# A graph network's setup on one core: one block up to the count pass, tile counts first, node counts on ScalarE

### What does this kernel compute?

```python
h = jnp.maximum(_layernorm(x, axis=-1), 0.0)
x = x + gcn(h)     # two convolutions: deg = segment_sum(ones, dst) with self loops, msg = h[src]*dinv[src]*dinv[dst]
h = jnp.maximum(_layernorm(x, axis=-1), 0.0)
# layer 1: batch norm over all edges of edge_attr @ ee_w1 + ee_b1, then relu, @ ee_w2, summed by dst
e = jax.nn.relu(_bn(edge_attr @ ee_w1 + ee_b1, ee_g1, ee_bb1)) @ ee_w2 + ee_b2
h = h + jax.ops.segment_sum(e, dst, num_segments=N)
z = h + jax.ops.segment_sum(h[src], dst, num_segments=N)
z = jax.nn.relu(_bn(z @ mlp_w1 + mlp_b1, mlp_g1, mlp_bb1))
x = x + jax.nn.relu(_bn(z @ mlp_w2 + mlp_b2, mlp_g2, mlp_bb2))
```

### What does the change do?

The first three blocks become one. The narrow row is spread first; VectorE counts narrow, wide and unit tiles, and ScalarE counts the node tiles as sums of signs. The edge features' first 10 chunks are loaded ahead of the node features, and centred by VectorE (odd) and GpSimd (even); the row blocks, narrow first, come between chunk 9 and chunk 10, with four buffers of their own; chunks 10 to 19 are all centred by VectorE. The squares of the node features and their scaling with relu move to ScalarE, one window at a time, and the table is stored in five parts.

```diff
...
+                def load_features(n):
+                    sp.wait_ge(s_gram, n - FBUFS + 1)
+                    sp.dma_start(feat[n % FBUFS][:], attr_by_part[:, n]).then_inc(s_feat[n % FBUFS], 16)
+
+                sp.dma_start(last_int, A["dst_last"]).then_inc(s_const, 16)
+                sp.dma_start(tile_iota, A["tile_iota"]).then_inc(s_const, 16)
+                sp.dma_start(narrow_int, A["dst_last_narrow"]).then_inc(s_const, 16)
+                for n, t in (("step_iota", step_iota), ("node_id", node_id)):
+                    sp.dma_start(t[:], A[n]).then_inc(s_ids, 16)
                 for n in range(FBUFS):
                     sp.dma_start(feat[n][:], attr_by_part[:, n]).then_inc(s_feat[n], 16)
                 sp.dma_start(block_mask[:], A["block_mask"]).then_inc(s_mask, 16)
                 sp.dma_start(fold[:], A["fold"]).then_inc(s_mask, 16)
+                sp.wait_ge(s_ints, 1)
+                for t, n in ((dst_all, "dst"), (dst_next, "dst_next"), (src_all, "src")):
+                    sp.dma_start(t.bitcast(I32), A[n].rearrange("(p c) -> p c", p=WINDOW)).then_inc(s_dst, 16)
+                for n, t in (("ident", ident), ("node_iota", node_iota)):
+                    sp.dma_start(t[:], A[n]).then_inc(s_ident, 16)
+                for n in range(FBUFS, EARLY):
+                    load_features(n)
                 sp.dma_start(nodes[:], by_window(A["x"])).then_inc(s_x, 16)
-                for n in range(FBUFS, FCHUNKS):
-                    sp.wait_ge(s_gram, n - FBUFS + 1)
-                    sp.dma_start(feat[n % FBUFS][:], attr_by_part[:, n]).then_inc(s_feat[n % FBUFS], 16)
+                for n, t in (("next_node", next_node), ("general_shift", general_shift)):
+                    sp.dma_start(t[:], A[n]).then_inc(s_par, 16)
+                for k, n in enumerate(ROWS):
+                    sp.dma_start(rows[:, k, :], A[n].unsqueeze(0).broadcast_to([P, DIM])).then_inc(s_par, 16)
+                sp.dma_start(ew1[:], A["L1_gnn_ee_w1"]).then_inc(s_par, 16)
+                for k, n in enumerate(MATS):
+                    sp.dma_start(mats[:, k, :], A[n]).then_inc(s_par, 16)
+                for k, n in enumerate(COLPARS):
+                    sp.dma_start(cols[:, k:k + 1], A[n].unsqueeze(1)).then_inc(s_par, 16)
+                for n in range(EARLY, EARLY + FBUFS):
+                    load_features(n)
                 sp.wait_ge(s_wrow, 5)
...
+                for n in range(EARLY + FBUFS, FCHUNKS):
+                    load_features(n)
...
+                dve.wait_ge(s_ids, 32)
+                v.tensor_scalar(below[:], node_id[:], -0.5, None, ALU.add).then_inc(s_below, 1)
+                dve.wait_ge(s_feat[0], 16)
+                link(dve, v.tensor_reduce(pilot[:], feat[0][:].rearrange("p r f -> p f r"), AX.X, ALU.add))
+                v.tensor_scalar(pilot[:], pilot[:], 1.0 / (WINDOW * FROWS), None, ALU.mult).then_inc(s_gval, 1)
+                dve.wait_ge(s_gmat, 1)
+                v.tensor_copy(pilot[:], bank[0][0:WINDOW, 0:EDIM]).then_inc(s_gval, 1)
+                dve.wait_ge(s_gmat, 2)
+                link(dve, v.tensor_copy(mean_col[:, 0:1], bank[0][0:EDIM, 0:1]))
+
+                def count_tiles(table, x, into):
+
+                    link(dve, v.tensor_scalar(compared[:, 0:table.shape[1]], table, x, None, ALU.is_lt,
                                               ALU.add, accum_out=into))
 
-
-                for w in range(WINDOWS):
-                    count_tiles(last_all, WINDOW, node_id[:, w:w + 1], tile_of[:, w:w + 1])
-                    if w == 10:
-
-
-                        dve.wait_ge(s_feat[0], 16)
-                        link(dve, v.tensor_reduce(pilot[:], feat[0][:].rearrange("p r f -> p f r"), AX.X, ALU.add))
-                        v.tensor_scalar(pilot[:], pilot[:], 1.0 / (WINDOW * FROWS), None, ALU.mult).then_inc(s_gval, 1)
-                        dve.wait_ge(s_gmat, 1)
-                        v.tensor_copy(pilot[:], bank[0][0:WINDOW, 0:EDIM]).then_inc(s_gval, 1)
-                        dve.wait_ge(s_gmat, 2)
-                        link(dve, v.tensor_copy(mean_col[:, 0:1], bank[0][0:EDIM, 0:1]))
-                link(dve, v.tensor_scalar(tile_of[:], tile_of[:], float(TILES - 1), None, ALU.min))
-                v.tensor_copy(tile_of_int[:], tile_of[:]).then_inc(s_tiles, 1)
-
-                for j in range(WB):
-                    count_tiles(wide_all, P, step_iota[:, j:j + 1], t_wide[:, j:j + 1])
-                link(dve, v.tensor_scalar(t_wide[:], t_wide[:], float(TILES - 1), None, ALU.min))
-                link(dve, v.tensor_copy(wide_idx[:], t_wide[:]))
-                link(dve, v.tensor_tensor(w_wide[:], step_iota[:, 0:WB], t_wide[:], ALU.subtract))
-                link(dve, v.tensor_scalar(w_wide[:], w_wide[:], float(EWIN), None, ALU.mult))
-                v.tensor_scalar(wcol[:], w_wide[:], float((EWINS - 1) * EWIN), None, ALU.min).then_inc(s_wt, 1)
+                def center_features(n):
+                    dve.wait_ge(s_feat[n % FBUFS], 16 * (n // FBUFS + 1))
+                    v.tensor_tensor(feat[n % FBUFS][:], feat[n % FBUFS][:],
+                                    pilot[:].unsqueeze(1).broadcast_to([WINDOW, FROWS, EDIM]),
+                                    ALU.subtract).then_inc(s_cent[1], 1)
 
                 for j in range(CB):
-                    count_tiles(narrow_all, P, step_iota[:, j:j + 1], t_narrow[:, j:j + 1])
+                    count_tiles(narrow_all, step_iota[:, j:j + 1], t_narrow[:, j:j + 1])
...
+                for j in range(WB):
+                    count_tiles(wide_all, step_iota[:, j:j + 1], t_wide[:, j:j + 1])
...
-                    count_tiles(window_all, P, w_unit[:, j:j + 1], t_unit[:, j:j + 1])
+                    count_tiles(window_all, w_unit[:, j:j + 1], t_unit[:, j:j + 1])
...
+                dve.wait_ge(s_sign, WINDOWS)
+                link(dve, v.tensor_scalar(tile_of[:], signs[:], 0.5, TILES / 2, ALU.mult, ALU.add))
+                link(dve, v.tensor_scalar(tile_of[:], tile_of[:], float(TILES - 1), None, ALU.min))
+                v.tensor_copy(tile_of_int[:], tile_of[:]).then_inc(s_tiles, 1)
+
+
+                for n in range(1, EARLY, 2):
+                    center_features(n)
+                dve.wait_ge(s_dst, 48)
+                link(dve, v.tensor_tensor(dst_all, dst_all.bitcast(I32), dst_next.bitcast(I32), ALU.is_gt))
+                link(dve, v.tensor_scalar(src_all, src_all.bitcast(I32), float(FIRST_HALF), None, ALU.is_ge, ALU.add,
+                                          accum_out=col[0:WINDOW, 1:2]))
+                v.tensor_reduce(col[0:WINDOW, 0:1], dst_all, AX.X, ALU.add).then_inc(s_falls, 1)
+
+                dve.wait_ge(s_falls_all, 1)
+                v.tensor_scalar(flags[:, 0:1], bank[3][0:1, 0:1], 0.0, None, ALU.is_equal)
+                v.tensor_copy(halves[:, 1:2], bank[3][0:1, 1:2])
+                v.tensor_scalar(halves[:, 0:1], bank[3][0:1, 1:2], -1.0, float(EDGES), ALU.mult, ALU.add)
+
+                for n, (kind, j) in enumerate(blocks):
+                    b = n % RB
+                    whole_row, made = got_rows[:, b, :], made_rows[:, b, :]
+                    dve.wait_ge(s_got[b], 16 * (n // RB + 1))
+                    if n >= RB:
+                        dve.wait_ge(s_rowturn, n - RB + 1)
+                    if kind == "wide":
+
+                        v.tensor_scalar(made[:, 0:SUPER], whole_row, w_wide[:, j:j + 1], None,
+                                        ALU.subtract).then_inc(s_made, 1)
+                        continue
...
+                dve.wait_ge(s_x, 16)
+                link(dve, v.tensor_reduce(x_sums, nodes[:], AX.X, ALU.add))
+                v.tensor_scalar(x_sums, x_sums, -1.0 / DIM, None, ALU.mult).then_inc(s_xmean, 1)
+                for n in range(EARLY, FCHUNKS):
+                    center_features(n)
...
+                dve.wait_ge(s_square, WINDOWS)
+                rsqrt(dve, x_rstd, 1.0 / DIM)
...
+                def gram_chunk(n):
+                    if n < EARLY:
+                        pe.wait_ge(s_cent[n % 2], n // 2 + 1)
+                    else:
+                        pe.wait_ge(s_cent[1], n - EARLY // 2 + 1)
...
+                for n in range(EARLY):
+                    gram_chunk(n)
+                pe.wait_ge(s_falls, 1)
+                nc.tensor.matmul(bank[3][0:1, 0:2], ones[0:WINDOW, 0:1], col[0:WINDOW, 0:2], start=True,
+                                 stop=True).then_inc(s_falls_all, 1)
+                pe.wait_ge(s_ident, 32)
+                pe.wait_ge(s_wt, 2)
+                for n, (c, rows_used) in enumerate(((wcol, WB), (ccol, CB), (t_wide, WB), (w_unit, UB))):
+                    nc.tensor.transpose(bank[6][0:rows_used, n * P:(n + 1) * P], c[:], ident[:]).then_inc(s_wturn, 1)
+
+                for n, (kind, j) in enumerate(blocks):
+                    pe.wait_ge(s_made, n + 1)
+                    if n >= 2:
+                        pe.wait_ge(s_rowcopy, n - 1)
```

(165 more changed lines are left out.)

232 lines of the change are left out of this document (78 added, 154 removed).

### What did one profiled run look like?

The page is one execution under the profiler, slowest core; times in us unless marked ns, Lnnn a source line. Parts: engine busy times, 40 slices in busy tenths (PEclk is TensorE's granted clock), DMA queues, the critical chain, the costliest instruction groups (busy, mean ns, idle before and its releaser), DMA issues. The chain is left out here.

```text
span 3021.4 us, 49343 instructions
## 1 busy us (share of the span) xinstructions
PE 2090.9 (69%) x15249; PEld 1822.6 (60%) x15251; DVE 1507.1 (50%) x4011; ACT 1501.1 (50%) x1737; POOL 172.1 (6%) x98
## 2 busy tenths in 40 slices
PE   3841245555555556999999943999999922499961
PEld 1420133333333336999999943999999912499941
DVE  5974589999999982333333251333333056100001
ACT  0000101234566665666666723666666900599970
POOL 1584100000000000000000000000000010000000
PEclk9975589999999997999999976999999966799985
DMA  3321100011112224222222204222222220443303
GB/s 111 128 82 54 53 7 22 35 46 49 65 71 79 80 84 146 78 78 78 78 78 79 73 3 149 78 78 78 78 78 78 95 69 23 172 157 134 148 1 85
DMA packets 134266, 238.54 MB, mean 79 GB/s; under 512 B 24287, under 2 KB 109894, under 8 KB 127555
## 3 DMA queue, kind: packets, MB, share of 16 engines
q1 hardware_dynamic: 126580, 226.69, 21.5%
q0 software_dynamic: 7504, 9.47, 1.1%
HBM read 179.94 MB, written 56.06 MB: 78 GB/s over the span
## 5 line engine op out<-in xcount | busy, mean ns | idle before, releaser
L1264 PE MATMUL bank<-ring,parts 128*128 128x368 f32 x4998 | 909.3, 337 | 95.1 <-ACT ring L1187 75.3
L1264 PEld LDWEIGHTS bank<-ring,parts 128*128 128x128 f32 x4998 | 838.3, 190 | 124.6 <-issue 98.3
L1012 PE MATMUL bank<-hot_key,hot_low 128*128 128x400 bf16 x1968 | 405.0, 352 | 335.2 <-DVE hot_key L1031 285.4
L1031 DVE TENSOR_SCALAR hot_key<-key_iota,key_steps,worth_steps 128x400 bf16<-128x400 bf16 x1968 | 599.5, 379 | 0.0
L1187 ACT ACTIVATE ring<-raw 128x2208 fp32r<-128x2208 uint8 (+1 forms) x272 | 556.5, 2080 | 12.6 <-DMA raw<-counts 9.5
L1012 PEld LDWEIGHTS bank<-hot_key,hot_low 128*128 128x128 bf16 x1968 | 275.4, 145 | 465.3 <-issue 437.1
L1286 PEld LDWEIGHTS bank<-onehot,edge_msg 128*128 128x128 f32 x3520 | 427.0, 193 | 8.2 <-ACT edge_msg L1176 8.2
L1200 DVE TENSOR_TENSOR onehot<-node_iota,dst_steps 128x512 f32<-128x512 f32 x220 | 152.3, 692 | 555.0 <-PE bank L1286 554.9
L1286 PE MATMUL bank<-onehot,edge_msg 128*128 128x64 f32 x3520 | 421.2, 273 | 7.6 <-ACT edge_msg L1176 7.6
L1176 ACT ACTIVATE edge_msg<-bank 128x1024 f32<-128x1024 f32 x220 | 225.8, 1026 | 369.2 <-PE bank L1274 369.2
L960 ACT ACTIVATE staged<-bank 128x400 uint16<-128x400 f32 x391 | 196.2, 502 | 427.1 <-PE bank L1012 417.5
(11 more groups left out here) (215 smaller groups left out, 1129.3 us busy)
## 6 DMA issues: line engine op xcount, KB each, us to landing
raw<-counts SPq DMA_DIRECT2D x51, 2300.0 KB, 8.4
counts<-staged SPq DMA_DIRECT2D x97, 400.0 KB
attr_ring<-in_attr_tiles SPq DMA_DIRECT2D x880, 16.0 KB, 1.7
feat<-in_edge_attr SPq DMA_DIRECT2D x20, 625.0 KB
table<-nodes SPq DMA_DIRECT2D x3, 3125.0 KB
table_sb<-table SPq DMA_DIRECT2D x18, 384.0 KB, 3.5
nodes<-in_x SPq DMA_DIRECT2D x1, 3125.0 KB
x_rows<-in_x SPq DMA_DIRECT2D x1, 3125.0 KB
```

The costliest lines, as they stand in the source:

```text
L1012: last = nc.tensor.matmul(flat_banks[:, bass.ds(at, BLOCK)], hot_low[:, h, :, k], hot_key[:, h, k, :], start=False, stop=False, skip_group ...
L1031: last = v.tensor_scalar(hot_key[:, h, k, :], key_iota[:], key_steps[:, bass.ds(i * (2 * BATCH) + (h * BATCH + k), 1)], worth_steps[:, bas ...
L1264: last = nc.tensor.matmul(bank[g % 2][:, 0:GCOLS], parts[:, at + s, part, :], ring[:, n % CRING, s, :], start=(k == s == part == 0), stop= ...
```

### How fast was the old version?

| what | us |
|---|---|
| time before, median of 3 runs | 3020.91 (3020.25 to 3021.78) |
| the profiled execution's own time; its span | 3023.17; 3021.4 |
| last one-partition row prepared; rows spread | 10.4; 34.7 to 51.7 |
| pilot mean of the edge features | 63.6 to 67.5 |
| count of narrow, wide and unit tiles: mean of one | 1.84, 1.03, 1.84, and 0.08 for each read of the sum |
| centring of the node features on VectorE | 160.6 to 190.8, four passes of 6.8 |
| columns turned into integers | 190.9 to 196.8 |
| degree windows; edge statistics | 196.8 to 262.4; 263.8 to 273.9 |
| row blocks: wide, then narrow | 277.9 to 285.7, 286.7 to 339.7 |
| scaling of the nodes begins; store of the table issued | 343.25; 352.0 |
| count pass's first block | 384.1 |
| granted TensorE clock at 66 to 166, 183 to 200, 225 to 330 | 0.95, 0.83, 0.50 |
| first chunk's eight sums, the next chunk's eight | 3.62, 2.31 |

### What was expected?

The prediction took the setup's serial chain through VectorE as the bound: scaling starts at 329 us against 343.25, 14 less, plus about 5 from the table's store, 19 us in sum. It forecast 3002 us, range 2987 to 3016.

### What happened to the run time?

The edit saved 0.64% of the run time.

Measured: 3000.31 us, median of three runs (2999.46 to 3005.53), against 3020.91 before; the ratio is 0.9936, 95% interval 0.9914 to 0.9959. The changed kernel beside the kernel before on another chip gave 3000.17 against 3016.88, ratio 0.9942 (0.9925 to 0.9958). The profiled execution took 3000.31 us, its span is 2998.5 us (3021.4 before).

The account below looks back on a forecast made before the run.

Parts of the forecast that it names:

- The gain is largely given back: Setup: chunks 1 to 9 wait behind VectorE's counts, chunks 10 to 19 behind row blocks, degree windows behind the last centring.
- Counts done: Setup's start: rows prepared 10 us, spread over partitions 17, pilot mean 4, 27 VectorE counts with small steps 53: 84 us.
- Nine chunks: Feature chunks 1 to 9 through TensorE after the counts, about 4.9 us each: 45 us, ending at 130.
- Row blocks: After chunk 9: sixteen narrow blocks 53 us, seven wide ones 12, ending at 195 us.
- Columns and node sums: Behind the row blocks, ahead of the late ten chunks: 13 us, ending at 208 us.
- Ten chunks until the last centring: Chunks 10 to 19 after columns and node sums, until the last one is centred: 42 us, ending at 250.
- Degree windows: Behind the last centring: GpSimd gathers 1.5 us each, VectorE waiting 13.5 us a set; 62 us, ending at 312.
- Edge statistics, a root and the barrier: Last setup term ahead of scaling the nodes: 17 us, ending at 329.
- Start of the scaling: End of the summed setup chain, where node scaling begins: 329 us against 343.25 before, 14 less.
- the table's store: Behind the scaling's start: store begins after a fifth of the scaled nodes, not all and a barrier; about 5 us more saved.
- The strongest way to the other side: TensorE at half clock for chunks 10 to 19, about 9 us each; last centring 25 us later, 3027 us; held unlikely.
- the third of the waits that the prediction named: In the setup, feature chunks 10 to 19 wait for the row blocks; no separate size given for the wait.

### Why was the prediction right, and where its steps missed?

The forecast was 3002 us, range 2987 to 3016; 3000.3 was measured. The forecast saved 19 us in the setup ahead of the count pass (the first of the passes over all edges); the trace shows 15.5, the pass beginning at 368.6 us and not at 384.1. The other 5 us of that first measurement came behind the setup, in code that the change leaves alone but for the semaphore of one wait; from the first read of the table on, its length varied between 1877 and 1886 us over eight traces. The kernel before took 3020.9 us in the first measurement and 3017.0 and 3016.9 in two later ones, and beside the last of these, on another chip, the changed program saved 16.7 us. The closeness of 3002 to 3000.3 is therefore partly luck: by the setup alone it would have been 3005.

**The main cause.** The gain comes from the fifty node counts that moved from VectorE to ScalarE. With them back on VectorE, and all else as in the changed kernel, the count pass began at 419.21 us and not at 368.59: they are worth 50.6 us. All the rest of the change together costs 35.1 us (419.21 against 384.12 before), and 50.6 less 35.1 is the measured 15.5.

**"The gain is largely given back, because the new order puts waits in series that ran side by side before."** Right, and two of the waits that the prediction named were shown by edits. The larger: VectorE centres feature chunk 1 only behind all its counts, and TensorE sat idle for 39.6 us for it. With the first ten chunks centred on GpSimd instead, they were summed beside the counts, the count pass began at 328.46 us, 40.1 us earlier, and the time was 2959.0 us, 57.9 under the kernel before. The smaller: the degree windows stand behind the last centring; with two of their five sets ahead of chunks 10 to 19, the count pass came 13.4 us earlier.

**The sum, term by term, forecast and measured.** Counts done: 84 and 79.6 us, mostly because two small VectorE operations that took 1.9 and 2.0 us in the kernel before took 0.17 each. Nine chunks: 45 and 45.3. Row blocks: 65 (53 narrow, 12 wide) and 73.2 (58.1 and 15.1). Columns and node sums: 13 and 9.3, as one operation of 3.8 us took 0.2. Ten chunks until the last centring: 42 and 42.2. Degree windows: 62 and 65.9, where the same stage of the kernel before took 65.6 (196.8 to 262.4). Edge statistics, a root and the barrier: 17 and 14.8. Start of the scaling: 329 and 330.3.

Why these small operations shrank can be read from the kernel before, in VectorE's timeline beside GpSimd's:

```profile
116.02 2.90 POOL L572 TENSOR_TENSOR feat<-feat,pilot 125x1280 f32<-125x1280 f32 x1 [2.01 <-DMA feat<-in_edge_attr]
117.04 1.91 DVE L472 TENSOR_SCALAR t_wide<-t_wide 128x7 f32<-128x7 f32 x1
...
192.10 3.83 DVE L499 TENSOR_SCALAR col_int<-col_int 16x128 int32<-16x128 int32 x1
192.93 2.91 POOL L572 TENSOR_TENSOR feat<-feat,pilot 125x1280 f32<-125x1280 f32 x1
```

Each ended within 0.1 us of a centring on GpSimd (118.95 and 118.92 us, 195.93 and 195.84). In the changed kernel GpSimd is idle at these operations, and they took 0.17 and 0.21 us. The prediction's 53 us for counts with small steps and 13 us for columns and sums go by the kernel before, and so leave out a gain that the change brings.

**The step that was mis-sized: the row blocks.** I carried over the narrow ones' 3.3 us each and took the twenty gathers that GpSimd now does between them as free. The stage took 8 us more than forecast: in 14 of the 16 narrow blocks one VectorE operation took 0.61 us and not 0.23, until the gather's descriptors were built, and the wide blocks waited longer for their rows. With the gathers moved behind the rows a narrow block took 3.3 us again and the blocks' end came 9 us earlier; 6.2 us of that reached the count pass. The degree windows, which I set 4 us too short, add to the miss; terms too long by 4, 4 and 2 us (counts, columns and sums, edge statistics) hid both.

**The second one: the table's store.** "About 5 us more" for storing it in five parts as the nodes are scaled was 2.6. The first store was issued 5.7 us after the stage began where it had been 8.8, and the count pass followed 32.6 us behind that store, 32.1 before: only the start moved, the write of the 3.2 MB is as long as ever.

**The strongest way to the other side: TensorE at half clock through the late ten chunks.** I put 25 us on that, if chunks 10 to 19 ran at half clock throughout. It did not happen. The granted clock was 0.50 (1.2 GHz) in the 9 us before, with TensorE nearly idle; the first of these chunks took 7.0 us, the next one 4.8, and the stretch's mean clock was 0.93. It cost 2 us and not 25.

**The order of the loads** was not in my sum, and rightly: with the node features loaded ahead of edge-feature chunks 4 to 9 again the count pass began at 366.3 us, 2.3 us earlier. Chunk 4 came 34 us later then, and nothing waited for it.

Left open: whether any of the time behind the setup belongs to the change (the one trace of before has the longest such stretch, 1886.3 us, the seven others 1877.3 to 1883.4), and how the 35.1 us that all but the counts cost divide. The three edits that relieved the new order took 40.1, 13.4 and 6.2 us off, 59.7 in all. If the effects add, the parts that help (a barrier less, the split store, the squares and scaling of nodes on ScalarE) are worth about 25 us between them, an estimate by subtraction that no run shows. Nor did any edit move chunks 10 to 19 ahead of the row blocks, the third of the waits that the prediction named.

### What carries over to other kernels?

Work taken off the engine that sets the time pays nearly in full, here 50.6 of 53 us, but the new order around it can cost most of that again. Look for what stands behind long work in the program order of an engine and is waited for elsewhere, here 1.5 us of centring that held TensorE for 40 us. A cheap producer for another engine belongs on whichever engine can run it at once, even if it takes twice as long there (2.9 us on GpSimd, 1.5 on VectorE). And when two queues are merged, price the instructions that now stand between each other, not only their sum.

### What did the runs show of the hardware?

- A VectorE comparison of 128x128 float32 that began 0.62 us into a gather's descriptor work on GpSimd took 0.61 us and not 0.23, ending with it. It was so in 14 of 16 blocks; moving the gathers away restored 0.226 us in all sixteen.
- The same hold stood in the kernel before: VectorE operations of 128x7 and 16x128 elements took 1.91 and 3.83 us beside GpSimd's centrings, ending with them, and 0.17 and 0.21 us where GpSimd had none.
- Gathers of 125 KB in flight beside the 625 KB feature loads: with the first twenty moved behind the rows, VectorE's wait for chunk 15 was 6.2 us and not 3.8; with twenty more running beside chunks 10 to 19, these took 50.7 us from first to last centring and not 42.3.
- TensorE's clock came back within one chunk: after 73 us at a granted 0.52 and 9 us nearly idle at 0.50 it took 4.43 + 2.67 us for the first chunk, then 2.32 + 2.50.
- The stretch from the first read of the table to the end, unchanged in every run, took 1877 to 1886 us over eight traces, a scatter as large as the effects of single edits here. The start of the count pass was 0.7 us apart in the two traces of the changed kernel, so it can tell edits of 2 to 6 us apart where the whole time could not.
